# Attention kernel on one core: probability-times-V products issued in pairs, with 26 probability buffers

**Trace summary.** The page is one execution under the profiler, slowest core; times in us unless marked ns, Lnnn a source line. Parts: engine busy times, 40 slices in busy tenths (PEclk is TensorE's granted clock), DMA queues, the critical chain, the costliest instruction groups (busy, mean ns, idle before and its releaser), DMA issues.

```text
span 609.6 us, 14922 instructions
## 1 busy us (share of the span) xinstructions
PE 526.4 (86%) x4003; PEld 245.9 (40%) x4065; DVE 478.9 (79%) x856; ACT 455.6 (75%) x949; POOL 332.4 (55%) x692
## 2 busy tenths in 40 slices
PE   0437689999999998988989898998989899989994
PEld 0124343544354434444344343444344434443432
DVE  6579888889889788976889678878889697879513
ACT  0324279888988898776987788877987788787882
POOL 5422449545763676473863658454853646463641
PEclk9957589999999999997999899999999999999998
DMA  5068104211330215021420306002430302030001
GB/s 140 9 182 253 44 3 155 80 41 43 136 100 20 63 65 172 4 60 36 152 82 1 95 1 207 26 17 78 147 86 1 97 2 80 3 97 2 2 5 49
DMA packets 50862, 43.24 MB, mean 71 GB/s; under 512 B 4864, under 2 KB 50816, under 8 KB 50816
## 3 DMA queue, kind: packets, MB, share of 16 engines
q1 hardware_dynamic: 47600, 42.36, 23.2%
q10 hardware_dynamic: 3216, 0.33, 0.4%
HBM read 21.31 MB, written 20.97 MB: 69 GB/s over the span
## 4 chain that ended last, share of the span: by engine, by line
PE 57%; DVE 9%; issue 9%; ACT 7%; DMA 6%; POOL 6%; ACTq 3%; SPq 2%; POOLq 0%; DVEq 0%; another core or an unknown queue 0%
PE pv_ps L822 16%; PE s_ps L789 15%; PE st_ps L803 15%; DVE tops L1019 4%; DMA q_op<-top_t 4%; ACT probs L653 3%; PE mix_ps L719 3%; PE mix_ps L768 3%; PE mix_ps L731 2%; DMA split_dram<-qk_p 1%; ACTq L697 1%; ACTq L702 1%; DVE tops L1028 1%; ACT diag L628 1%; SPq L528 1%
## 5 line engine op out<-in xcount | busy, mean ns | idle before, releaser
L653 ACT ACTIVATE probs<-st_ps 128x512 f32<-128x512 f32 (+2 forms) x624 | 321.8, 569 | 87.1 <-PE st_ps L803 54.7
L1019 DVE TENSOR_REDUCE tops<-s_ps 128x1 f32<-128x512 f32 (+4 forms) x496 | 296.0, 633 | 67.7 <-PE s_ps L789 62.6
L789 PE MATMUL s_ps<-k_op,q_op 96*128 96x128 bf16 (+3 forms) x1152 | 233.9, 282 | 28.2 <-DVE tops L1019 14.7
L803 PE MATMUL st_ps<-q_op,k_op 128*128 128x512 bf16 (+3 forms) x706 | 204.7, 326 | 1.3 <-ACT probs L653 0.6
L1188 POOL TENSOR_SCALAR_AFFINE_SELECT probs<-probs 128x128 f32<-128x128 f32 (+2 forms) x368 | 124.5, 351 | 121.3 <-ACT probs L653 118.1
L822 PE MATMUL pv_ps<-probs,v_op 128*32 128x512 f32 (+3 forms) x1536 | 164.7, 501 | 0.9 <-POOL probs L1188 0.5
L803 PEld LDWEIGHTS st_ps<-q_op,k_op 128*128 128x128 bf16 x768 | 68.3, 98 | 150.2 <-ACT probs L653 101.4
L789 PEld LDWEIGHTS s_ps<-k_op,q_op 96*128 96x128 bf16 x1152 | 100.3, 100 | 63.1 <-DVE tops L1019 24.4
L628 ACT ACTIVATE diag<-s_ps 128x512 f32<-128x512 f32 x128 | 76.7, 599 | 15.1 <-PE s_ps L789 15.1
L1146 POOL TENSOR_SCALAR_AFFINE_SELECT diag<-diag 128x1024 f32<-128x1024 f32 x64 | 70.3, 1098 | 32.2 <-ACT diag L628 30.5
L1028 DVE TENSOR_REDUCE tops<-diag 128x8 f32<-128x1024 f32 x64 | 77.5, 1211 | 5.9 <-POOL diag L1146 5.4
(11 more groups left out here) (113 smaller groups left out, 424.7 us busy)
## 6 DMA issues: line engine op xcount, KB each, us to landing
split_dram<-qk_p SPq DMA_DIRECT2D x36, 384.0 KB, 3.4
q_op<-split_dram SPq DMA_DIRECT2D x32, 288.0 KB
k_op<-split_dram SPq DMA_DIRECT2D x32, 288.0 KB
x_all<-L_attn_x SPq DMA_DIRECT2D x4, 512.0 KB, 8.4
out<-y SPq DMA_DIRECT2D x8, 256.0 KB, 2.4
split_dram<-qk_p SPq DMA_DIRECT2D x6, 288.0 KB, 4.2
split_dram<-probs SPq DMA_DIRECT2D x6, 288.0 KB, 4.0
split_dram<-qk_p SPq DMA_DIRECT2D x6, 96.0 KB, 2.2
```

The lines of the kernel that those rows point to most:

```text
L653: act.activation(probs[:, n % RING, 0:w], st_ps[:, n % STBANKS, 0:w], ACT.Exp, scale=SCALE)\
L789: mm = pe.matmul(s_ps[:, n % SBANKS, c * w:(c + 1) * w], q_op[0:MROW, par, h, P * i:P * (i + 1)], k_op[0:MROW, par, h, P * k0:P * (k0 + nk ...
L803: mm = pe.matmul(st_ps[:, n % STBANKS, c * nq:(c + 1) * nq], k_op[:, par, h, P * kb:P * (kb + 1)], q_op[:, par, h, q0:q0 + nq], start=True ...
L1019: dve.tensor_reduce(tops[:, half, i % 4, heads[0]:heads[-1] + 1, slot], s_ps[:, n % SBANKS, 0:len(heads) * nk * P].rearrange("p (h k) -> p ...
```

**Starting point.**

- time, median of 3: 608.0 us (606.2 to 610.43)
- span of the profiled execution: 609.6 us
- TensorE matmul busy: 526.4 us (86%)
- VectorE busy: 478.9 us (79%)
- ScalarE busy: 455.6 us (75%)
- GpSimd busy: 332.4 us (55%)
- probabilities times V (L822), matmuls busy: 164.7 us, 1536 records
- row-maximum scores (L789), matmuls busy: 233.9 us, 1152 records
- probability scores (L803), matmuls busy: 204.7 us, 706 records

**Computes.**

```python
xn = layernorm(x)
qkv = einsum('bhce,ef->bhcf', split_heads(xn), Wqkv) + bqkv    # q, k, v of 8 features each
att = einsum('bhqe,bhke->bhqk', q, k) / sqrt(8)
mask = tril(ones(c, c), k=-1)          # strictly lower triangle
att = softmax(att * mask)              # masked scores are 0, not -inf: their exp still counts
s = (einsum('bhqk,bhke->bhqe', att, v) merged over heads) @ Wr + br
g = silu(fp8_round(xn / input_scale) * input_scale @ (weight_fp8 * weight_scale).T + bias)
out = x + s * g
```

**Change tried.** The 12 products of a step are issued as six pairs: the second product of a pair follows the first in TensorE's queue with no scores between them. Eight of the 12 products stand one to four units later than before, and two stand one unit earlier. Since probabilities live longer, `probs` gets 26 buffers in place of 13, indexed over the two steps of a round. To make room, `gate`, `v_all` and `num` hold 16 blocks of tokens (two batches) in place of 32, with the waits that reuse needs. The denominators' counts, which were written once for all batches, are rewritten by ScalarE for pieces from the fifth on. The gate's product is issued four units later. The same replacement of `piece_block` by `kept_block` and of `n % RING` by `ring_slot` is left out below where it repeats.

```diff
@@ -49,6 +49,8 @@
 PT = 512
 PB = PT // P
 PIECES = TOK // PT
+KEPT = 2 * CB
+HELD = KEPT // PB
 NP3 = 3
 ROWS = NP3 * NP3 * HE
 MROW = 96
...
@@ -106,6 +108,11 @@
 def slot_before(n, slots, units):
 
     return (n - slots) % units, int(n < slots)
+
+
+def ring_slot(n, par):
+
+    return (NAU * par + n) % RING
 
 
 SU = score_units()
...
@@ -125,10 +132,10 @@
 PV_OF = [PV.index((u[0], u[1])) for u in AU]
 MASKED = [n for n, (half, kb, _, q0, _) in enumerate(AU) if q0 == kb * P]
 NMASK = len(MASKED)
-RING = 13
+RING = 26
 SBANKS, STBANKS = 3, 3
-assert NAU % RING == 0 and NAU % STBANKS == 0 and NSU % SBANKS == 0
-PV_AT = (7, 10, 15, 19, 22, 26, 28, 29, 35, 38, 40, 42)
+assert 2 * NAU % RING == 0 and NAU % STBANKS == 0 and NSU % SBANKS == 0
+PV_AT = (11, 11, 18, 18, 25, 25, 30, 30, 38, 38, 42, 42)
 assert all(at > units[-1] for at, units in zip(PV_AT, PV_UNITS))
 
 DIAG_DONE = [n for n, u in enumerate(SU) if u[0]][1::2]
...
@@ -150,7 +157,7 @@
            "fill k": 16, "read k": 19, "mid k": 19, "low k": 21, "split": 23, "scale": 23, "near": 26, "far": 29,
            "rescale": 35, "fill v": NAU + 4, "read v": NAU + 5, "fill vt": NAU + 12, "read vt": NAU + 14,
            "fill suf": NAU + 18, "read suf": NAU + 19, "fill ffn": NAU + 20, "read ffn": NAU + 21,
-           "gate": NAU + 24, "keep v": NAU + 5, "tanh": NAU + 23}
+           "gate": NAU + 28, "keep v": NAU + 5, "tanh": NAU + 23}
 FINISH = {"divide": NAU + 5, "times": NAU + 17, "fill ot": NAU + 23, "read ot": NAU + 24, "fill y": NAU + 26,
           "read y": NAU + 27, "add": NAU + 27}
 AT = {"max 0": 1, "fill out 0": 6, "read out 0": 7, "fill rows 0": 9, "read rows 0": 10, "v": 23,
...
@@ -307,9 +314,9 @@
 
         split_dram = nc.dram_tensor("split_dram", (2, H, HE, NP3, NP3, TOK), BF16, kind="Internal").ap()
         x_all = sb("x_all", [P, NBLK, D])
-        gate = sb("gate", [P, NBLK, D])
-        v_all = sb("v_all", [P, NBLK, H, VC])
-        num = sb("num", [P, NBLK, H, VC])
+        gate = sb("gate", [P, KEPT, D])
+        v_all = sb("v_all", [P, KEPT, H, VC])
+        num = sb("num", [P, KEPT, H, VC])
         q_op = sb("q_op", [P, 2, G, C], BF16)
         k_op = sb("k_op", [P, 2, G, C], BF16)
         v_op = sb("v_op", [P, 2, CB, G, 32])
...
@@ -419,6 +426,13 @@
         def piece_block(p):
             return 8 * (p // 2) + 4 * (1 - p % 2)
 
+        def kept_block(p):
+
+            return 8 * (p % HELD // 2) + 4 * (1 - p % 2)
+
+        def kept_batch(u):
+            return CB * (step_batch(u) % 2)
+
         def piece_carry(p):
             return p + p // 2
 
...
@@ -605,12 +619,19 @@
                     act.activation(x_dq[:, :], x_q[:, :], ACT.Copy, scale=isc[:, 0:1]).then_inc(S["xdq_done"], 1)
                 elif stage == "keep v":
                     act.wait_ge(S["v_done"], p + 1)
-                    act.activation(v_all[:, bass.ds(piece_block(p), PB), :, 0:HE],
+                    if later(p, HELD):
+                        act.wait_ge(S["v_op_ready"], 2 * p - 4)
+                    act.activation(v_all[:, bass.ds(kept_block(p), PB), :, 0:HE],
                                    v_p[:, :, :].rearrange("p n (h e) -> p n h e", e=HE), ACT.Copy)\
                         .then_inc(S["v_copied"], 1)
                 elif stage == "read suf":
                     act.wait_ge(S["suf_full"], p + 1)
-                    act.activation(num[:, bass.ds(piece_block(p), PB), :, 0:HE],
+                    if later(p, HELD):
+                        act.wait_ge(S["o_done"], p - HELD + 1)
+                        act.activation(num[:, bass.ds(kept_block(p), PB), :, HE],
+                                       count[:, bass.ds(4 * (1 - p % 2), PB)].rearrange("p (n a) -> p n a", a=1)
+                                       .to_broadcast([P, PB, H]), ACT.Copy).then_inc(S["count_set"], 1)
+                    act.activation(num[:, bass.ds(kept_block(p), PB), :, 0:HE],
                                    mix_ps[:, :].rearrange("p (n h e) -> p n h e", n=PB, e=HE), ACT.Copy)\
                         .then_inc(S["suf_done"], 1)
                 elif stage == "tanh":
...
@@ -642,7 +663,9 @@
                 act.activation(top_t[:, half, :], mixb_ps[0:NP3 * G, 0:PT], ACT.Copy)\
                     .then_inc(S["rows_copied"], 1)
 
-            def exps(n, t):
+            def exps(n, u, par):
+
+                t = 2 * u + par
                 half, kb, heads, q0, nq = AU[n]
                 act.wait_ge(S["st_full"], NAU * t + n + 1)
                 m, back = slot_before(n, RING, NAU)
...
@@ -820,7 +843,7 @@
                     _, _, heads, q0, nq = AU[n]
                     for c, h in enumerate(heads):
                         mm = pe.matmul(pv_ps[32 * h:32 * (h + 1), q0 - half * PT:q0 - half * PT + nq],
-                                       v_op[:, par, kb, h, :], probs[:, n % RING, c * nq:(c + 1) * nq],
+                                       v_op[:, par, kb, h, :], probs[:, ring_slot(n, par), c * nq:(c + 1) * nq],
                                        start=(m in (0, NPV1)), stop=(m + 1 in (NPV1, NPV)), skip_group_check=True)
                 mm.then_inc(S["pv_done"], 1)
 
...
```

More of the change, by code:

```diff
@@ L399, in program @@
                 xs_done half_done fine_done pos_done neg_done far_done xq_done xdq_done
-                ffn_full z_done th_done sig_done gate_done
+                count_set ffn_full z_done th_done sig_done gate_done
                 upper_loaded0 upper_loaded1 lower_loaded0 lower_loaded1 s_full diag_copied diag_masked
@@ L437, in products @@
             if stage == "times":
-                mine = num[:, bass.ds(piece_block(p), PB), :, :]
+                mine = num[:, bass.ds(kept_block(p), PB), :, :]
                 if later(p):
@@ L450, in products @@
                     engine.wait_ge(S["y3_done"], p)
-                engine.tensor_tensor(y2[:, :, :], y1[:, :, :], gate[:, bass.ds(blk, PB), :], ALU.mult)\
+                engine.tensor_tensor(y2[:, :, :], y1[:, :, :], gate[:, bass.ds(kept_block(p), PB), :], ALU.mult)\
                     .then_inc(S["y2_done"], 1)
@@ L652, in exps @@
                 w = len(heads) * nq
-                act.activation(probs[:, n % RING, 0:w], st_ps[:, n % STBANKS, 0:w], ACT.Exp, scale=SCALE)\
+                act.activation(probs[:, ring_slot(n, par), 0:w], st_ps[:, n % STBANKS, 0:w], ACT.Exp, scale=SCALE)\
                     .then_inc(S["exp_done"], 1)
@@ L668, in do @@
                 if what == "AU":
-                    exps(of[0], 2 * u + par)
+                    exps(of[0], u, par)
                 elif what == "SU" and SU[of[0]][0]:
@@ L909, in weights @@
                 dve.wait_ge(S["weights_used"], 2)
-                for b in range(B):
+                for b in range(2):
                     dve.tensor_copy(num[:, CB * b:CB * (b + 1), :, HE],
@@ L949, in prepare @@
                     else:
-                        dve.wait_ge(S["setup_dve"], 3 + B)
+                        dve.wait_ge(S["setup_dve"], 3 + 2)
                     dve.tensor_tensor_scan(suf_t[:, ::-1], mix_ps[:, ::-1], turned(p)[:, :],
@@ L996, in finish @@
                         dve.wait_ge(S["o_done"], p)
-                    dve.reciprocal(rden[:, :, :], num[:, bass.ds(piece_block(p), PB), :, HE])\
+                    dve.reciprocal(rden[:, :, :], num[:, bass.ds(kept_block(p), PB), :, HE])\
                         .then_inc(S["den_inverted"], 1)
@@ L1044, in gather @@
                 n = 2 * t + (1 if half else 2)
-                mine = num[:, bass.ds(CB * step_batch(u) + 4 * half, 4), bass.ds(step_head(u, par), G), :]
+                mine = num[:, bass.ds(kept_batch(u) + 4 * half, 4), bass.ds(step_head(u, par), G), :]
                 dve.wait_ge(S["e0_ready"], n)
@@ L1134, in prepare @@
                     pool.wait_ge(S["sig_done"], p + 1)
-                    pool.tensor_tensor(gate[:, bass.ds(piece_block(p), PB), :], z[:, :, :], th[:, :, :], ALU.mult)\
+                    pool.tensor_tensor(gate[:, bass.ds(kept_block(p), PB), :], z[:, :, :], th[:, :, :], ALU.mult)\
                         .then_inc(S["gate_done"], 1)
@@ L1179, in load_v, with mask_exps @@
                 pool.tensor_copy(v_op[:, par, :, :, 0:VC],
-                                 v_all[:, bass.ds(CB * step_batch(u), CB), bass.ds(step_head(u, par), G), :])\
+                                 v_all[:, bass.ds(kept_batch(u), CB), bass.ds(step_head(u, par), G), :])\
                     .then_inc(S["v_op_ready"], 1)
-            def mask_exps(n, t):
+            def mask_exps(n, u, par):
+                t = 2 * u + par
                 half, kb, heads, q0, nq = AU[n]
                 wait_apart(pool, S["exp_done"], NAU * t + n + 1)
-                tile = probs[:, n % RING, 0:len(heads) * nq].rearrange("p (h q) -> p h q", q=nq)[:, :, 0:P]
+                tile = probs[:, ring_slot(n, par), 0:len(heads) * nq].rearrange("p (h q) -> p h q", q=nq)[:, :, 0:P]
                 pool.affine_select(out=tile, in_=tile, compare_op=ALU.is_gt, fill=0.0, base=0,
```

(2 more changed lines are left out.)

**Outcome.** Slower: a run takes 11.3% more time than it did.

The changed kernel takes 677.09 us (672.91 to 681.74, 4 runs), against 607.85 us for the kernel before, timed with it: 1.1133 times as long, 95% interval 1.1064 to 1.1203. The profiled execution took 681.74 us, with a span of 680.0 us.

What follows compares the result with a forecast made beforehand. The prediction took TensorE to set the pace inside the loop. A saving of at most 21 us, less 10 us given back through longer bursts, made 11 us net: 597 us, range 586 to 609.

Steps and rivals of the forecast that it cites:

- so time taken off TensorE's queue shortens the step: Inside the loop TensorE sets the pace, busy 31.80 of 34 us; less queue time shortens steps if others keep pace.
- The saving: In TensorE's queue, a second product directly behind the first saves 0.22 us per pair, 21 us at most for 96.
- The cost that I feared: Longer bursts drain three score banks, giving back 10 us; at worst VectorE loses 0.35 us each, 620 us (slower: 0.14).
- The extra buffers, halved tables and count copies: Added buffers, halved tables and the small added copy of the counts were claimed to cost nothing on the path.

**Why the prediction was wrong.**

The forecast was 597 us, 11 us faster; the kernel took 677.09 us, 69 us slower, 95% interval of the ratio 1.1064 to 1.1203.

**The main cause.** Pairing moved products of probabilities times V out of the places in TensorE's queue where they had covered other engines' work. (A place is the number in `PV_AT`: the unit of scores behind which a product stands.) The costliest place is the chain from the last row-maximum scores through VectorE, which takes the maxima, and GpSimd, which splits them into three parts, to TensorE's transposes of these parts behind unit 29. There TensorE's wait inside the loop grew from 1.8 to 22.3 us. Moving only the pair that stood one unit behind these transposes to just ahead of them brought the kernel from 677.09 to 655.08 us. Placing all six pairs to cover a wait brought it to 631.2 us. Breaking up all pairs, with each product at its new place or one unit ahead of it, left it at 678.91 us. With the products back at their old places, and all buffers and tables as in the change, it took 609.79 us.

**The step that failed** is "so time taken off TensorE's queue shortens the step": the sum had no term for the places that the products leave. TensorE was busy for 31.80 of 34 us, and I took that share as proof that any order of its work costs the same. With the products at their new places it was busy for 28.79 of 34 us: the share was that high because products stood in the waits. Moving work in the queue of the busiest engine isn't free: its order decides which waits are covered. The diff showed it: twelve old places became six, and three products left the stretch between unit 26, the last scores that these maxima need, and the transposes behind unit 29.

**The saving was sized right, and didn't matter.** I forecast 0.22 us per pair; a 256-wide and a 512-wide product together save 0.23 us at their place. That is at most 96 x 0.23 = 22 us, and what the new places uncovered cost more. With one pair per step placed so that it still covered its wait, the kernel took 609.47 us against 609.79 us with none; the 3.7 us that 16 pairs would save are too few to be told from the spread of the times.

**The cost that I feared was the wrong one.** I feared that two products in a row drain the three banks of scores and starve VectorE, and priced that at up to 620 us. With all bursts broken up and the products left near their new places the kernel still took 678.91 us, and with all six bursts kept at covering places it took 631.2 us. Bursts are not the cause of the 69 us. They may still cost about what they save: breaking them up gave up the saving as well. Whether they have a share in the 25 us that are still lost at the covering places stays open. Most of these lie in units 12 to 21, with 1.33 us per step more than before; about half of that is one more uncovered wait, for ScalarE to empty the bank that the small transposes share. Waits for masked probabilities (7.8 us in the loop) come on top.

**Half clock made it worse, by at most about a third.** The stretch of the loop from 100 to 580 us, before and after; the third figure from the end is the granted clock:

```profile
100.00:580.00 480.00, 447.67 (x3582) 208.09 (x3632) 394.67 (x683) 398.91 (x844) 279.31 (x617) 0.99 0.22 67
```

```profile
100.00:580.00 480.00, 418.43 (x3159) 193.75 (x3160) 346.12 (x606) 350.16 (x738) 247.81 (x533) 0.94 0.21 65
```

A mean of 0.94 with levels of 1 and 0.5 means 0.06 / 0.5 x 480 = 58 us at the lower one, against 10 us before. Even if TensorE alone set the pace all that time, this costs about (58 - 10) / 2 = 24 us of the 69; the means of the whole executions, 0.928 and 0.955, give 22 us. The fall comes with the waits: from 337 to 340 us, right behind a wait of 2.45 us at the transposes, the granted clock is 0.50, and the pair of a 128-wide and a 512-wide product took 2.30 us until the next instruction (337.02 to 339.32). In a step at a clock of 1.00 it took 1.22 us:

```profile
295.17 1.28 PE L845 MATMUL pv_ps<-probs,v_op 128*32 128x128 f32 x16
296.39 0.34 PE L826 MATMUL st_ps<-q_op,k_op 128*128 128x384 bf16 x1
```

With all pairs broken up the clock over the same stretch of the loop was 0.96, and the kernel was no faster; with the six covering pairs it was 1.00. No run separates the clock from the waits.

**The extra buffers, halved tables and count copies** were put at nothing on the path. With all products at their old places and the rest of the change kept, the kernel took 1.0051 times the kernel before, interval 1.0005 to 1.0098: they cost 3 us or so, at most 1%.

**What to carry to other kernels.**

Before moving work in the queue of the busiest engine, list for each wait in its queue what stands between the last instruction that feeds the other engines' chain and the instruction that needs the result; that filler is part of the schedule, and a high busy share (31.80 of 34 us here) can be its merit. When a move makes all other engines idle longer, ask first whether the busiest one stopped for something: idle engines may be waiting for it, not starving by the shape of its work. A test with nearly the same places and no grouping tells the two apart, and so does the same group moved by one unit across the wait.

**What the runs showed of the hardware.**

A fall to half clock came with waits of 2.45 and 2.89 us in an otherwise busy loop: the granted clock is 0.50 from 337 to 340 us, behind the first, and from 303 to 309 us, from the end of the second; it is 1.00 again from 310 us, with TensorE at work without a break since the wait. The changed kernel, behind the wait of 2.89 us and one step later:

```profile
303.25 0.40 PE L812 MATMUL s_ps<-k_op,q_op 96*128 96x128 bf16 x2 [2.89 <-DVE tops L1042]
...
304.17 3.21 PE L845 MATMUL pv_ps<-probs,v_op 128*32 128x512 f32 x16
307.32 0.61 PE L826 MATMUL st_ps<-q_op,k_op 128*128 128x512 bf16 x1
...
344.39 1.71 PE L845 MATMUL pv_ps<-probs,v_op 128*32 128x512 f32 x16
346.03 0.39 PE L826 MATMUL st_ps<-q_op,k_op 128*128 128x512 bf16 x1
```

The pair of a 512-wide and a 384-wide product takes 3.15 us at a granted clock of 0.50 (304.17 to 307.32), and 1.64 us at 1.00 (344.39 to 346.03). That is a factor of 1.92, close to the ratio of TensorE's two levels, 1.2 and 2.4 GHz. The Trainium skill, page "TensorE: Matmul & The Clock Gate", section "Part 1: The HAM clock gate", says that an idle TensorE is put on the half rate and that activity releases it; the trace agrees, with the clock at 0.50 behind the wait and back at 1.00 once TensorE had worked on.

In the chain from the row maxima to the transposes that TensorE waits for, two GpSimd instructions on 16 elements a partition (L1182 and L1190, at 334.04 and 335.43 us) took 0.70 and 0.73 us where their neighbours took 0.22 to 0.25 us; the same two took 0.25 and 0.22 us in most of the other steps. VectorE was running other work at those moments; no run here isolates the reason.
